# Making the product-key tables piece by piece inside the first attention's loop

**Profiler page.** One profiled execution on the slowest core, in us unless ns is written; L12 is line 12 of the kernel. 1 busy time (PEld: TensorE's weight loads), 2 busy tenths in 40 slices (PEclk: granted clock), 3 DMA queues, 4 the chain that ended last, 5 costly groups with the idle time before them and its releaser, 6 DMA issues. The chain is left out here.

```text
span 1805.2 us, 47296 instructions
## 1 busy us (share of the span) xinstructions
PE 1649.3 (91%) x18008; PEld 1383.0 (77%) x18008; DVE 1327.5 (74%) x5035; ACT 675.1 (37%) x1814; POOL 133.4 (7%) x181
## 2 busy tenths in 40 slices
PE   2999995799999999999999999999977899898568
PEld 2899995588888888888788888888866688787445
DVE  5556555978888888888888888888872666777544
ACT  1878882532123123112212311321201677676212
POOL 2000000000000000000000000000002111131334
PEclk7999996899999999999999999999978899999779
DMA  8211113000111121021020000000002122231131
GB/s 275 71 52 57 54 44 131 7 2 2 31 31 20 14 31 32 3 31 31 5 29 26 27 2 26 26 2 13 14 14 52 36 90 78 78 108 53 53 115 59
DMA packets 67365, 82.45 MB, mean 46 GB/s; under 512 B 16315, under 2 KB 59013, under 8 KB 66646
## 3 DMA queue, kind: packets, MB, share of 16 engines
q1 hardware_dynamic: 55286, 58.53, 12.0%
q0 software_dynamic: 7712, 16.88, 3.1%
q10 hardware_dynamic: 4160, 4.19, 0.7%
HBM read 59.32 MB, written 25.30 MB: 47 GB/s over the span
## 5 line engine op out<-in xcount | busy, mean ns | idle before, releaser
L979 PE MATMUL pe_ps_o<-pe_up,pb_hid 128*128 128x256 f32 x2048 | 450.0, 381 | 1.4 <-DVE pb_hid L1221 1.4
L979 PEld LDWEIGHTS pe_ps_o<-pe_up,pb_hid 128*128 128x128 f32 x2048 | 388.8, 191 | 52.9 <-DVE pb_hid L1221 1.6
L1061 ACT ACTIVATE pb_hid<-pe_ps_h,pe_back 128x512 f32<-128x512 f32 x256 | 175.8, 687 | 416.9 <-PE pe_ps_h L956 416.9
L956 PE MATMUL pe_ps_h<-pe_x_hi,pe_down_hi 128*128 128x256 f16 x1024 | 280.9, 274 | 0.9 <-ACT pb_hid L1061 0.8
L956 PE MATMUL pe_ps_h<-pe_x_lo,pe_down_hi 128*128 128x256 f16 x1024 | 279.6, 273 | 0.0
L956 PE MATMUL pe_ps_h<-pe_x_hi,pe_down_lo 128*128 128x256 f16 x1024 | 279.5, 273 | 0.0
L503 ACT ACTIVATE a_pr<-a_ps_s,a_mx 128x77 f32<-128x77 f32 x1024 | 238.4, 344 | 72.3 <-DVE a_mx L574 69.7
L1221 DVE TENSOR_TENSOR pb_hid<-pb_hid,pe_ps_w 128x512 f32<-128x512 f32 x256 | 164.4, 683 | 100.2 <-PE pe_ps_w L969 99.7
L404 PE MATMUL a_ps_v<-a_vals_bd,a_pT 128*128 128x136 f32 (+1 forms) x1280 | 194.8, 284 | 0.6 <-ACT a_pT L495 0.6
L404 PEld LDWEIGHTS a_ps_v<-a_vals_bd,a_pT 128*128 128x128 f32 x1280 | 176.4, 193 | 15.7 <-issue 3.5
L574 DVE TENSOR_REDUCE a_mx<-a_ps_s 128x4 f32<-128x308 f32 x256 | 116.6, 474 | 97.5 <-PE a_ps_s L378 96.9
(11 more groups left out here) (240 smaller groups left out, 2361.0 us busy)
## 6 DMA issues: line engine op xcount, KB each, us to landing
slots_d<-in_blank SPq DMA_DIRECT2D x8, 520.0 KB, 10.3
a_x_all<-in_x ACTq DMA_DIRECT2D x4, 1024.0 KB, 14.8
a_xa<-in_x POOLq DMA_DIRECT2D x32, 128.0 KB, 2.3
a_xr<-in_x SPq DMA_DIRECT2D x32, 128.0 KB, 2.1
pb_hid<-in_down SPq DMA_DIRECT2D x1, 4096.0 KB, 18.2
x<-a_xo SPq DMA_DIRECT2D x32, 128.0 KB, 1.7
pe_x<-x SPq DMA_DIRECT2D x16, 256.0 KB, 7.6
pe_up<-in_up SPq DMA_DIRECT2D x1, 4096.0 KB, 12.5
```

Of the source, the lines that this page charges most:

```text
L956: last = pe.matmul(ps_h[:, g % 2, j, :], w_part[:, c, f, :], x_part[:, p, c, :], start=(c == 0 and n == 0), stop=(c == DC - 1 and n == 2))
L979: last = pe.matmul(ps_o[:, q, :], hid[:, p, f, q * P:(q + 1) * P], up[:, f, :], start=(f == 0), stop=(f == NF - 1))
L1061: act.activation(hid[:, p, 2 * g:2 * g + 2, :], ps_h[:, g % 2], ACT.Gelu, scale=back[:, 0:1]).then_inc(hid_ready, 1)
```

**Timings so far.**

| what | before |
|---|---|
| median of 3 runs | 1807.21 us (1803.8 to 1809.09) |
| the profiled execution: its time, its span | 1806.9 us, 1805.2 us |
| busy: TensorE, VectorE, ScalarE | 1649.3, 1327.5, 675.1 us |
| TensorE's weight loads | 1383.0 us |
| mean granted clock of TensorE | 0.952 |
| stretch 145 to 262 us (attention's loop): TensorE, weight loads, VectorE, ScalarE busy | 117.00, 107.20, 70.42, 94.13 us of 117.00, clock 1.00 |
| stretch 284.80 to 301.10 us (experts open): TensorE, VectorE, ScalarE busy | 13.82, 9.03, 2.23 us of 16.30, clock 0.51 |
| stretch 301.10 to 318.40 us: the same | 2.10, 10.66, 7.86 us of 17.30, clock 0.50 |

**Task.**

```python
def _L0_xattn_ref(Q_in, K_in, V_in, W_q, W_k, W_v, W_o):      # 16 heads of 16, 77 context rows
    Q, K, V = _split_heads(Q_in @ W_q.T), _split_heads(K_in @ W_k.T), _split_heads(V_in @ W_v.T)
    attn = jax.nn.softmax(jnp.einsum('bhqd,bhkd->bhqk', Q, K) / jnp.sqrt(jnp.float32(D_K)), axis=-1)
    ...
    return concat @ W_o.T

def _L0_ffn_ref(x, w_q, keys, expert_down, expert_up, norm_w):  # H=8, NKEYS=64, K=8, 4096 experts
    xn = _rmsnorm(x, norm_w)
    q = (xn @ w_q.T).reshape(b, t, H, 2, DK)
    sim1 = jnp.einsum('bthd,hkd->bthk', q[..., 0, :], keys[:, :, 0, :])
    sim2 = jnp.einsum('bthd,hkd->bthk', q[..., 1, :], keys[:, :, 1, :])
    s1, i1 = jax.lax.top_k(sim1, K)
    s2, i2 = jax.lax.top_k(sim2, K)
    ...
    hidden = jax.nn.gelu(jnp.einsum('btd,bthkd->bthk', xn, expert_down[fi]), approximate=False)
    hidden = hidden * jax.nn.relu(fs)
    return jnp.einsum('bthk,bthkd->btd', hidden, expert_up[fi])

x = x + _L0_xattn_ref(_layernorm(x, axis=-1), ctx_1024, ctx_1024, ...)
x = x + _L0_ffn_ref(_layernorm(x, axis=-1), ...)
```

**Modification.** The key products, the peaks, the scale and the halves leave the opening of product_key_experts. Methods of ProductKeys do them in pieces in the first attention's steps, which pass a new argument `prep`; all of that attention's steps are now written out (the hardware loop is gone from TensorE, ScalarE and VectorE). A step calls `products` on TensorE just ahead of its output product, `copies` on ScalarE after its last exponentials, and `on_vector` on VectorE after its statistics. Key products: steps 4 to 11, four of 16 slices of half the depth each, in the unused half of `ps_w`. Peaks: steps 4 to 13, 1024 columns a step. Scale: steps 14 to 19. High halves on ScalarE: steps 19 to 28, 1024 columns a step; low halves on VectorE: a step later each. The halves share their memory with `x_all`, which the attention's first statistics use.

```diff
@@ attention
+              ..., prep=None):
...
         if fresh:
-            x_all, st_all = sb("x_all", [P, TILES, D]), sb("st_all", [P, TILES, 6])
+            x_all, st_all = prep.x_all, sb("st_all", [P, TILES, 6])
...
-            for i in range(-3, FIRST):
-                step(i, 0, i)
-            with eng.Fori(FIRST // 2, (LAST + 1) // 2) as t:
-                for c in range(2):
-                    step(t * 2 + c, t, c)
-            for i in range(LAST + 1, TILES + 1):
+            for i in range(-3, TILES + 1):
                 step(i, 0, i)
...
+        spare = ps_w[:, D:2 * D]
...
@@ attention, TensorE's step
+                    if prep:
+                        prep.products(pe, i, spare, ident)
                     for k in range(DC):
                         last = pe.matmul(ps_w[:, 0:DR], yoT[:, 1, k, :], wo[:, k, :], start=(k == 0), stop=(k == DC - 1))
...
@@ attention, ScalarE's step
                 exps(i + 1, (c + 1) % 2, 1)
+                if prep:
+                    prep.copies(act, i, spare, out_ready)
...
@@ attention, the end of VectorE's step
                     dve.tensor_copy(mv[:, bass.ds(i - 1, 1), :], ag[:].unsqueeze(1)).then_inc(stats, 1)
+                if prep:
+                    prep.on_vector(dve, i, spare)
@@ ProductKeys
+PIECES = 4
+PIECE = NF * P // PIECES
+FOUND = DC * PIECES + 7
+FOLD_AT, MOST_AT, SPLIT_AT = 4, 15, 19
...
+    def products(self, pe, i, bank, ident):
+        r = i - FOLD_AT
+        if r == 0:
+            pe.wait_ge(self.keys_loaded, 48)
+        if 0 < r <= 2 * PIECES:
+            pe.wait_ge(self.fold_copied, r)
+        if 0 <= r < 2 * PIECES:
+            c, g = divmod(r, PIECES)
+            for s in range(4):
+                last = pe.matmul(bank[:, s * NKEYS:(s + 1) * NKEYS], self.wq[:, 4 * g + s, c * P:(c + 1) * P],
+                                 self.kT[:, 4 * g + s, :], start=True, stop=True)
+            last.then_inc(self.fold_ready, 1)
+        if i == MOST_AT:
+            pe.wait_ge(self.found, FOUND)
+            for k in range(2):
+                last = pe.transpose(bank[0:1, k * P:(k + 1) * P], self.peaks[:, k:k + 1], ident[:])
+            last.then_inc(self.most_ready, 1)
+        if i == MOST_AT + 2:
+            pe.wait_ge(self.found, FOUND + 1)
+            pe.matmul(bank[:, 0:2], self.one_row[:], self.most[:], start=True, stop=True).then_inc(self.most_ready, 1)
+        if i == MOST_AT + 4:
+            pe.wait_ge(self.found, FOUND + 2)
+    def copies(self, act, i, bank, bank_written):
+        r = i - FOLD_AT
+        if 0 <= r < 2 * PIECES:
+            act.wait_ge(self.fold_ready, r + 1)
+            act.wait_ge(bank_written, i)
+            act.activation(self.fold[:, r * 4 * NKEYS:(r + 1) * 4 * NKEYS], bank, ACT.Copy,
+                           scale=self.nw[:, r // PIECES:r // PIECES + 1]).then_inc(self.fold_copied, 1)
+        n = i - SPLIT_AT
+        if 0 <= n < 2 + DC * PIECES:
+            if n == 0:
+                act.wait_ge(self.fit_ready, 1)
+            hi, lo, full, scale = self.piece(n)
+            act.activation(hi, full, ACT.Copy, scale=scale).then_inc(self.hi_ready, 1)
+    def piece(self, n):
+        at = slice((n % 2) * PIECE, (n % 2 + 1) * PIECE)
+        if n < 2:
+            return self.fold_hi[:, at], self.fold_lo[:, at], self.fold[:, at], self.fit[:, 1:2]
+        c, j = divmod(n - 2, PIECES)
+        at = slice(j * PIECE, (j + 1) * PIECE)
+        hi, lo = (self.halves[:, h, c].rearrange("p f r -> p (f r)")[:, at] for h in range(2))
+        return hi, lo, self.raw[:, c, at], self.to_fit[:, c:c + 1]
+    def on_vector(self, dve, i, bank):
+        r = i - FOLD_AT
+        if r == 0:
+            dve.memset(self.one_row[:], 1.0).then_inc(self.found, 1)
+            dve.wait_ge(self.down_loaded, 16)
+        if 0 <= r < DC * PIECES:
+            c, j = divmod(r, PIECES)
+            dve.tensor_reduce(self.parts[:, r:r + 1], self.raw[:, c, j * PIECE:(j + 1) * PIECE], AX.X, ALU.max,
+                              apply_absolute_value=True).then_inc(self.found, 1)
+        k = r - DC * PIECES
+        if 0 <= k < 2:
+            dve.wait_ge(self.fold_copied, 2 * PIECES)
+            dve.tensor_reduce(self.fold_parts[:, k:k + 1], self.fold[:, k * PIECE:(k + 1) * PIECE], AX.X, ALU.max,
+                              apply_absolute_value=True).then_inc(self.found, 1)
+        if k == 2:
+            dve.wait_ge(self.found, DC * PIECES + 3)
+            dve.tensor_reduce(self.peak[:], self.parts[:].rearrange("p (c j) -> p c j", c=DC), AX.X, ALU.max).then_inc(self.found, 1)
+            dve.tensor_reduce(self.peaks[:, 1:2], self.fold_parts[:], AX.X, ALU.max).then_inc(self.found, 1)
+            dve.wait_ge(self.found, DC * PIECES + 5)
+            dve.tensor_tensor(self.peak[:], self.peak[:], self.nw[:], ALU.mult).then_inc(self.found, 1)
+            dve.wait_ge(self.found, DC * PIECES + 6)
+            dve.tensor_reduce(self.peaks[:, 0:1], self.peak[:], AX.X, ALU.max, apply_absolute_value=True).then_inc(self.found, 1)
+        if i == MOST_AT + 1:
+            dve.wait_ge(self.most_ready, 1)
+            dve.tensor_reduce(self.most[:], bank[0:1, 0:2 * P].rearrange("p (k n) -> p k n", k=2), AX.X, ALU.max).then_inc(self.found, 1)
+        if i == MOST_AT + 3:
+            dve.wait_ge(self.most_ready, 2)
+            dve.tensor_scalar(self.unit[:], bank[:, 0:2], 1e-30, 1.0 / DS, ALU.max, ALU.mult).then_inc(self.found, 1)
+            dve.wait_ge(self.found, FOUND + 2)
+            dve.reciprocal(self.fit[:], self.unit[:]).then_inc(self.found, 1)
+            dve.tensor_scalar(self.back[:], self.unit[:], 1.0 / YS, None, ALU.mult)
+            dve.wait_ge(self.found, FOUND + 3)
+            dve.tensor_scalar(self.to_fit[:], self.nw[:], self.fit[:, 0:1], None, ALU.mult).then_inc(self.fit_ready, 1)
+        n = i - SPLIT_AT - 1
+        if 0 <= n < 2 + DC * PIECES:
+            dve.wait_ge(self.hi_ready, n + 1)
+            if n == 0:
+                dve.wait_ge(self.fit_ready, 1)
+            hi, lo, full, scale = self.piece(n)
+            dve.scalar_tensor_tensor(lo, full, scale, hi, ALU.mult, ALU.subtract).then_inc(self.lo_ready, 1)
+        if n == 2 + DC * PIECES:
+            dve.wait_ge(self.lo_ready, 2 + DC * PIECES)
@@ product_key_experts, TensorE
-            pe.wait_ge(pk.keys_loaded, 48)
-            for c in range(DC):
-                if c:
-                    pe.wait_ge(fold_copied, c)
-                for s in range(NS):
-                    last = pe.matmul(ps_s[:, s // PH, (s % PH) * NKEYS:(s % PH + 1) * NKEYS],
-                                     wq[:, s, c * P:(c + 1) * P], kT[:, s, :], start=True, stop=True)
-                last.then_inc(fold_ready, 1)
...
             turn(0)
-            pe.wait_ge(limit, 4)
...
             pe.wait_ge(x_split, 1)
...
@@ ScalarE
-            for c in range(DC):
-                act.wait_ge(fold_ready, c + 1)
-                act.activation(fold[:, c * NS * NKEYS:(c + 1) * NS * NKEYS], ps_s[:].rearrange("p g n -> p (g n)"), ACT.Copy,
-                               scale=nw[:, c:c + 1]).then_inc(fold_copied, 1)
...
-            act.activation(fold_hi[:].rearrange("p c n -> p (c n)"), fold, ACT.Copy, scale=fit[:, 1:2]).then_inc(hi_ready, 1)
-            for c in range(DC):
-                act.activation(down_hi[:, c].rearrange("p f r -> p (f r)"), raw[:, c], ACT.Copy,
-                               scale=to_fit[:, c:c + 1]).then_inc(hi_ready, 1)
...
@@ VectorE
-            dve.tensor_reduce(peak[:], raw, AX.X, ALU.max, apply_absolute_value=True).then_inc(limit, 1)
...
-            dve.tensor_reduce(peaks[:, 1:2], fold, AX.X, ALU.max, apply_absolute_value=True).then_inc(limit, 1)
             scale_dve(dve)
...
             norm(0)
             norm(1)
...
-            dve.scalar_tensor_tensor(fold_lo[:].rearrange("p c n -> p (c n)"), fold, fit[:, 1:2],
-                                     fold_hi[:].rearrange("p c n -> p (c n)"), ALU.mult, ALU.subtract).then_inc(fold_split, 1)
             split(0, 0)
-            for c in range(DC):
-                dve.wait_ge(hi_ready, c + 2)
-                last = dve.scalar_tensor_tensor(down_lo[:, c].rearrange("p f r -> p (f r)"), raw[:, c], to_fit[:, c:c + 1],
-                                                down_hi[:, c].rearrange("p f r -> p (f r)"), ALU.mult, ALU.subtract)
-            last.then_inc(down_split, 1)
             winners(0, 0)
```

More of the change, by code:

```diff
@@ L101, in attention @@
 def attention(nc, tag, x_in, x_out, mv, ctxT, wqT, wkT, wvT, woT, bmask, ident_d, rope=None, mask=None,
-              identb_d=None, keep=None, also=(), late=(), fresh=False, route=None, early=None):
+              identb_d=None, keep=None, also=(), late=(), fresh=False, route=None, early=None, prep=None):
     with ExitStack() as ctx:
@@ L202, in attention @@
         NXA = 16 * (2 if mask is not None else 1)
-        FIRST, LAST = 2, TILES - 5
         def inside(k):
@@ L769, in __init__, with sb @@
```

(49 more changed lines are left out.)

**Forecast.** TensorE was taken to set the pace in the first attention's loop, while everything waits in the expert opening. Sum: 1807 - 18 saved + 23 cost - 3 unrolling = 1809 us, no change; range 1796 to 1820.

**Effect.** The edit hardly moved the run time (+0.17%).

| what | before | changed |
|---|---|---|
| median of 19 runs each | 1808.51 us (1803.8 to 1809.69) | 1810.4 us (1807.97 to 1814.63) |
| ratio of the runs' means, 95% interval | | 1.0017 (1.0011 to 1.0023), some 3 us |
| the profiled execution: its time, its span | 1806.9, 1805.2 us | 1813.81, 1812.1 us |
| first attention: last residual sum starts at | 282.17 us | 305.08 us |
| experts: first selection matrix copied at | 353.40 us | 357.70 us |

What follows compares the result with a forecast made beforehand.

Steps and rivals of the forecast that it cites:

- The saving: Opening of the expert stage: without the moved work the search gains 19 us, the first hidden groups 16; 18 us saved.
- Its limit: Expert opening: VectorE normalises the second pair first, its load queued behind the 4 MB table; pair about 301 us, search 309.
- The opposite case: Expert opening: a second pair not held up by the table would save 11 us more and give 1798 us.
- The cost of a step with products and a peak piece: First attention: products 0.85 us in each of eight steps; a VectorE piece about 0.6 us in each of 20 steps.
- The cost of a step with halves: First attention: VectorE's piece about 0.6 us in each of 20 steps, ScalarE's pieces some 0.3 us in ten steps.
- the way to slower: First attention: VectorE's and ScalarE's pieces delay TensorE one after the other, 1.1 us more in ten steps, for 1820 us.
- 0.5 us of slack: First attention's step: first half of the exponentials ends near 262.7 us, TensorE issues the scores needing it at 263.21 us.
- Unrolling: First attention: unrolling the loop may return 3 us.
- All terms of the attention together: First attention: costs 12 + 6.7 + 3 + 1.5 = 23 us, with 3 us back from unrolling.

**Why the prediction was right.**

The main cause of the measured outcome: the change trades 18.6 us saved in the opening of the experts for 22.9 us added to the attention, whose pace TensorE sets. The pieces cost 26.9 us there (4.0 come back from writing the loop out), and the larger part of that comes from where they stand in the step, not from their work: with the same pieces moved into VectorE's and ScalarE's idle times, the attention was 16.0 us shorter and the kernel took 1798.04 us, 0.9943 of the time before. Of the 10.9 us that stay, some 7 are the key products, which TensorE itself has to do, and some 3 ScalarE's copies of them.

Point by point, against the sum 1807 - 18 + 23 - 3 = 1809 us, no change; measured 1810.4 us, 1.0017 of the time before:

- The saving, 18 us forecast, measured 18.6 (71.23 to 52.62 us between the attention's last sum and the first selections). Its limit was named rightly: VectorE normalises the second pair before it splits the first, and that pair came behind the 4 MB table in the same queue. Counted from the stage's first transfer, the second pair, the first similarities and the first search came within 1 us of where they were forecast. The wait was 10.85 us; with the table queued after the pair it was 3.16 us, and the kernel took 1802.9 us. The Trainium skill, page "DMA: Bandwidth & Descriptors", section "Two DMAs through the same engine are not ordered", says that descriptors within one queue of one DMA engine start in order; this trace agrees, as VectorE had the pair at 324.60 us, just after the table issued at 310.12 us had taken its 13.8.
- The opposite case, a second pair not held up by the table, was forecast to save 11 us more. That was sized too high: the other order gave 7.0, since the pair still takes 3.16 us of its own, and the first search waited 6.41 us for its similarities instead of 5.73.
- The cost of a step with products and a peak piece, forecast at 0.85 us for the products on TensorE and 0.6 for VectorE's piece, measured 1.60 us. The products took 0.90: from the third scores to the fourth TensorE needed 3.54 us instead of 2.64. The other 0.70 is the peak piece, as a step with a peak alone was longer by as much. ScalarE's copy of the products, 0.49 us ahead of the copies that TensorE's value products wait for, was not in the forecast. It hides behind the peak piece: the step with a copy and a peak took 7.87 us, with a peak alone 7.88. With VectorE's pieces moved away it shows, at 0.35 us a step.
- The cost of a step with halves, forecast at 0.6 us for VectorE plus 0.3 for ScalarE, measured 1.03 us. The size was nearly right and the make-up wrong: the two do not add. Moving VectorE's part alone left these steps at 8.20 us, moving ScalarE's alone brought 7.95, moving both 7.17, the length of a step without pieces. So VectorE's part alone costs 0.78 us and ScalarE's alone 1.03. This also speaks against the way to slower that was named, one delay after the other for 1820 us: the pieces run side by side.
- The exponentials were taken to have 0.5 us of slack before TensorE waits for them. A 1.2 us piece alone on VectorE lengthened a step by 0.7 us, so that was right.
- Unrolling, forecast at 3 us back, gave 4.0: steps of 7.17 us where the loop had 7.25 and 7.40 in turn.
- All terms of the attention together were forecast at 20 us net and came to 22.9. By term, forecast and measured (the longer steps taken apart as above): peaks 6 and 7.1, products 6.7 and 7.2, halves 9 and 11.3, the scale 1.5 and 1.3, unrolling 3 and 4.0 back. Part of this is that a piece costs more than its share of the whole: 1024 columns of a peak took 1.20 us where an eighth of the 8192-column instruction is 1.08, and 1024 columns of a high half 1.16 us where a quarter of the 4096-column one (3.69 us) is 0.92. The Trainium skill, page "Perfetto Trace Analysis", section "Optimizing Scalar/DVE Operations", says that each instruction of these engines has an access overhead of its own, and that larger operations can help where the engine is saturated; these numbers agree that there is one, though neither engine was saturated here.

That 1809 came within 1.4 us of the median is in part luck. The forecast was 2 us above its base, a difference of two amounts of about 20; the trace has 4.3 us at the first selections. And the base, the median of three runs, was 1.3 us below the median of 19.

Three things stay open. In the two profiled executions the stretch from the first to the last selection matrix was 962.12 us before and 964.07 after; what makes these 2 us was not looked into, and they are less than the 6.7 us by which the changed kernel's own runs differ. Savings of a few us in the attention showed only in part in the times: the attention was 3.04 us shorter with ScalarE's high halves moved alone, and the median was no lower. And moving the pieces and the table together was not run, nor the table on another queue.

**What to carry to other kernels.**

Work moved out of an idle opening into a busy loop is not free because its engine shows idle time: each engine takes its program in order, and here a piece cost nothing only at the point of its engine's program where that engine waited; elsewhere it delayed the next instruction that TensorE, the bounding engine, needed. Find in the timeline which wait the piece would fill, on each engine that gets one, and place all of them; here moving VectorE's pieces made the attention 5.65 us shorter, moving ScalarE's 3.04 and moving both 15.98, since two pieces that hold up the same step hide each other. Work on the bounding engine itself has no such place: the products still cost TensorE 0.90 us in each of eight steps. And when compute ahead of a transfer's use goes away, look at the queue's order: the 4 MB load had always been early enough, and was then the next limit for the small load behind it.

**What the runs showed of the hardware.**

The key products' price on TensorE went with its clock: in the opening of the kernel before, 32 of their matmul records took 6.72 us at a granted clock of 0.51, near its 1.2 GHz level, which is 1.68 us for eight; in the attention, at a granted clock of 1.00 (its 2.4 GHz level), eight more records lengthened TensorE's sequence by 0.90 us. So the moved products became cheaper in the busy loop, some 7 us instead of 13.8 us in all, while VectorE's and ScalarE's pieces became dearer by being cut: the table's peak took 9.6 us in eight pieces and 8.62 us in one.
